# New engine orders with VectorE and GpSimd kept apart, a tensor_scalar exponent bias, stores by halves and spare TensorE products in an attention and FFN kernel

## The diff under test

- The lists of all four engines and the order of the loads are new. Some steps change engine: the centring of tile 0 goes from ScalarE to VectorE and that of tiles 1 and 3 to GpSimd; the normalising of y of tile 0 goes from GpSimd to VectorE; the smoothing for up of tile 1 goes from VectorE to GpSimd; all six weight checks are on ScalarE; "judged" now stands ahead of the last two VectorE steps.
- The exponent bias, a 128x1 product, is written as a tensor_scalar instead of a tensor_tensor.
- Every tile is stored in two halves, each as soon as its own residual sum is there; before, only the last tile was.
- Seven "warm" steps are added to TensorE's list, each a pair of products of the ones tile into a PSUM region that is not in use.
- Code for a sum in the store's DMA, which no tile used, is removed.

```diff
--- before.py
+++ after.py
@@ -20,6 +20,9 @@
+SPARE = 2
+SPARE_IN_GATE = 6
+SPARE_IN_SCORE = 7
...
 LOADS = """
-x0_half:0 x0_half:1 x:1 ctx_t:0 smooth_rows:0 other_rows:0 x:2 ctx:0 ctx_t:1 ctx_t:2 x:3 ctx:1 ctx:2 w_gate:0
-ctx_t:3 w_gate:1 ctx:3 w_up:0 w_up:1 w_down:0 w_down:1
+x0_half:0 x0_half:1 x:1 ctx_t:0 other_rows:0 smooth_rows:0 x:2 ctx_t:1 x:3 ctx:0 ctx_t:2 ctx:1 w_gate:0 ctx_t:3
+ctx:2 w_gate:1 ctx:3 w_up:0 w_up:1 w_down:0 w_down:1
 """
-LAST_HALVES = (0, 1)
-ADDED_BY_DMA = ()
+STORES = "half0:0 half0:1 half1:0 half1:1 half0:2 half1:2 half0:3 half1:3"
 DVE_ORDER = """
-x_stats0:0 x_stats1:0 x_mean:0 x_stats1:1 x_stats0:1 x_mean:1 spread_inv_gate:0 row_max:0 exp_bias:0 x_stats1:2
-spread_inv_up:0 exp_inv:0 x_stats0:2 x_mean:2 y_made0:0 y_made1:0 y_mean:0 spread_s_down:0 row_max:1 exp_bias:1
-y_var:0 spread_s_gate:0 x_stats0:3 x_t_kept0:2 exp_inv:1 x_stats1:3 x_mean:3 y_made0:1 most_up:0 row_max:2
-exp_bias:2 scale_up:0 inverse_up:0 y_made1:1 y_mean:1 most_gate:0 spread_inv_inter:0 exp_inv:2 inverse_gate:0
-y_made0:2 y_made1:2 y_mean:2 spread_s_up:0 row_max:3 exp_bias:3 y_var:2 smoothed_up:1 most_gate:1 scale_gate:1
-inverse_gate:1 exp_inv:3 most_up:1 y_made1:3 scale_up:1 y_made0:3 y_mean:3 inverse_up:1 most_gate:2 gate_made:0
-scale_gate:2 inverse_gate:2 most_up:2 up_made:0 inverse_up:2 inter_made:0 inter_clipped:0 gate_made:1
-most_gate:3 scale_gate:3 inverse_gate:3 most_inter:0 up_made:1 most_up:3 inverse_inter:0 gate_made:2
-inverse_up:3 rounded_up:3 up_made:2 inter_made:2 inter_clipped:2 most_inter:1 scale_inter:1 inverse_inter:1
-gate_made:3 most_inter:2 scale_inter:2 inverse_inter:2 up_made:3 inter_made:3 inter_clipped:3 down_scaled0:0
-down_scaled1:0 most_inter:3 down_scaled0:1 inverse_inter:3 down_scaled1:1 down_scaled0:2 res_added1:1
-down_scaled1:2 down_scaled0:3 res_added1:2 down_scaled1:3 res_added1:3 checked:3 checks_summed:0 judged:0
+x_stats0:0 x_stats1:0 x_mean:0 x_centred:0 x_stats0:1 x_stats1:1 x_mean:1 spread_s_gate:0 spread_inv_gate:0
+row_max:0 exp_bias:0 x_stats0:2 x_t_kept1:1 x_stats1:2 x_mean:2 spread_s_up:0 x_stats1:3 x_stats0:3
+spread_inv_inter:0 x_mean:3 row_max:1 exp_bias:1 exp_inv:0 y_made1:0 y_made0:0 spread_inv_up:0 y_var:0 row_max:2
+exp_bias:2 y_normed:0 exp_inv:1 exp_inv:2 y_made0:1 y_made1:1 y_mean:1 most_gate:0 scale_gate:0 inverse_gate:0
+y_var:1 row_max:3 exp_bias:3 most_up:0 scale_up:0 inverse_up:0 y_made0:2 y_made1:2 y_mean:2 q_kept_gate:0
+exp_inv:3 most_gate:1 y_var:2 y_made1:3 scale_gate:1 inverse_gate:1 y_made0:3 y_mean:3 q_kept_up:0 most_up:1
+scale_up:1 y_var:3 inverse_up:1 most_gate:2 gate_made:0 scale_gate:2 inverse_gate:2 most_up:2 spread_s_down:0
+scale_up:2 inverse_up:2 up_made:0 most_gate:3 gate_made:1 scale_gate:3 inverse_gate:3 up_made:1 most_up:3
+inter_clipped:0 scale_up:3 inverse_up:3 gate_made:2 inter_clipped:1 most_inter:0 scale_inter:0 up_made:2
+inverse_inter:0 inter_made:2 most_inter:1 inter_clipped:2 gate_made:3 q_kept_inter:0 inverse_inter:1
+most_inter:2 up_made:3 inverse_inter:2 inter_made:3 inter_clipped:3 down_scaled0:0 down_scaled1:0 most_inter:3
+down_scaled0:1 scale_inter:3 inverse_inter:3 down_scaled1:1 down_scaled0:2 res_added1:1 down_scaled1:2
+down_scaled0:3 checks_summed:0 judged:0 down_scaled1:3 res_added1:3
...
 ACT_ORDER = """
+x_t_kept1:0 x_t_kept0:0 exp_made:0 x_t_kept0:1 probs_t_kept:0 x_centred:2 x_t_kept1:2 x_t_kept0:2 exp_made:1
+probs_t_kept:1 y_squared:0 x_t_kept0:3 exp_made:2 x_t_kept1:3 probs_t_kept:2 checked:0 y_squared:1
+rounded_gate:0 exp_made:3 rounded_up:0 probs_t_kept:3 y_squared:2 checked:1 rounded_gate:1 y_squared:3
+q_kept_gate:1 rounded_up:1 silu_loaded:0 rounded_gate:2 q_kept_up:1 silu_made:0 rounded_up:2 q_kept_gate:2
+silu_made:1 rounded_gate:3 q_kept_up:2 q_kept_gate:3 silu_made:2 checked:2 q_kept_up:3 checked:3 silu_made:3
+q_kept_inter:1 rounded_inter:2 checked:4 q_kept_inter:2 rounded_inter:3 q_kept_inter:3 checked:5
 """
...
 POOL_ORDER = """
+x_rstd:0 x_centred:1 x_rstd:1 x_rstd:2 x_centred:3 x_rstd:3 y_mean:0 y_rstd:0 smoothed_gate:0 smoothed_up:0
+y_rstd:1 y_normed:1 smoothed_gate:1 smoothed_up:1 y_rstd:2 y_normed:2 smoothed_gate:2 smoothed_up:2 y_rstd:3
+y_normed:3 smoothed_gate:3 smoothed_up:3 inter_made:0 inter_made:1 smoothed_inter:0 rounded_up:3
+smoothed_inter:1 rounded_inter:0 scale_inter:1 smoothed_inter:2 rounded_inter:1 scale_inter:2 smoothed_inter:3
+res_added0:0 res_added1:0 res_added0:1 res_added0:2 res_added1:2 res_added0:3
 """
...
 PE_ORDER = """
-x_turned0:0 x_turned1:0 scored:0 x_turned1:1 x_turned0:1 probs_turned:0 attended0:0 attended1:0 scored:1
-x_turned0:2 x_turned1:2 probs_turned:1 attended0:1 scored:2 attended1:1 x_turned0:3 probs_turned:2 x_turned1:3
-attended0:2 attended1:2 scored:3 q_turned_up:0 q_turned_gate:0 probs_turned:3 attended0:3 attended1:3
-projected_gate:0 q_turned_gate:1 projected_up:0 q_turned_up:1 projected_gate:1 q_turned_gate:2 projected_up:1
-q_turned_up:2 projected_gate:2 q_turned_gate:3 projected_up:2 q_turned_inter:0 q_turned_up:3 projected_gate:3
-projected_up:3 lowered0:0 q_turned_inter:1 lowered1:0 q_turned_inter:2 lowered0:1 lowered1:1 lowered0:2
-q_turned_inter:3 lowered1:2 lowered0:3 lowered1:3 flag_summed:0
+warm:0 warm:1 warm:2 x_turned1:0 x_turned0:0 warm:3 scored:0 x_turned0:1 x_turned1:1 probs_turned:0 warm:4
+scored:1 x_turned1:2 x_turned0:2 attended1:0 attended0:0 probs_turned:1 x_turned0:3 scored:2 x_turned1:3
+attended0:1 probs_turned:2 attended1:1 scored:3 attended0:2 warm:5 attended1:2 q_turned_gate:0 probs_turned:3
+q_turned_up:0 attended1:3 attended0:3 projected_gate:0 q_turned_gate:1 warm:6 projected_up:0 q_turned_up:1
+projected_gate:1 q_turned_gate:2 projected_up:1 q_turned_up:2 projected_gate:2 q_turned_gate:3 projected_up:2
+q_turned_up:3 projected_gate:3 q_turned_inter:0 projected_up:3 q_turned_inter:1 lowered0:0 lowered1:0
+q_turned_inter:2 lowered0:1 lowered1:1 lowered0:2 q_turned_inter:3 lowered1:2 lowered0:3 lowered1:3
+flag_summed:0
 """
...
             eng.wait_ge(*made("row_max", n))
             eng.wait_ge(*made("x_rstd", n))
-            eng.tensor_tensor(exp_bias[:, t, :], row_top[:, t, :], x_neg_rstd[:, t, :],
+            eng.tensor_scalar(exp_bias[:, t, :], row_top[:, t, :], x_neg_rstd[:, t, :], None,
                               ALU.mult).then_inc(signal("exp_bias", n), 1)
 
...
-            def store(n):
...
-                if t == TILES - 1:
-
-                    for h in LAST_HALVES:
-                        sp.wait_ge(*made(f"res_added{h}", n))
-                        sp.dma_start(out[t][:, half(h)], res[:, t, half(h)]).then_inc(stored[t], 16)
-                    return
-                sp.wait_ge(*made("res_added0", n))
-                sp.wait_ge(*made("res_added1", n))
+            def store(n, h):
+                t = n % TILES
+                sp.wait_ge(*made(f"res_added{h}", n))
+                sp.dma_start(out[t][:, half(h)], res[:, t, half(h)]).then_inc(stored[t], 16)
 
+            for name, t in steps(STORES):
+                store(t, int(name[-1]))
...
+            def spare_products(n):
+
+                for _ in range(SPARE):
+                    if n < SPARE_IN_GATE:
+                        pe.matmul(gate_ps[:, 0:P], warm[:], warm[:], start=True, stop=True)
+                    elif n < SPARE_IN_SCORE:
+                        pe.matmul(warm_ps, warm[:], warm[:], start=True, stop=True)
+                    else:
+                        pe.wait_ge(*made("x_t_kept1", TILES - 1))
+                        pe.matmul(turn_ps[1][:, HALF - P:], warm[:], warm[:], start=True, stop=True)
 
...
-                "flag_summed": sum_flag,
+                "flag_summed": sum_flag, "warm": spare_products,
```

More of the change, by code:

```diff
@@ L53 @@
+inverse_inter:0 inter_made:2 most_inter:1 inter_clipped:2 gate_made:3 q_kept_inter:0 inverse_inter:1
+most_inter:2 up_made:3 inverse_inter:2 inter_made:3 inter_clipped:3 down_scaled0:0 down_scaled1:0 most_inter:3
+down_scaled0:1 scale_inter:3 inverse_inter:3 down_scaled1:1 down_scaled0:2 res_added1:1 down_scaled1:2
+down_scaled0:3 checks_summed:0 judged:0 down_scaled1:3 res_added1:3
 """
 ACT_ORDER = """
-x_centred:0 x_t_kept0:0 x_t_kept1:0 x_centred:1 exp_made:0 probs_t_kept:0 x_t_kept0:1 x_t_kept1:1 x_centred:2
@@ L56 @@
[L56 to L60, removed]
@@ L61 @@
-checked:4 checked:5
+x_t_kept1:0 x_t_kept0:0 exp_made:0 x_t_kept0:1 probs_t_kept:0 x_centred:2 x_t_kept1:2 x_t_kept0:2 exp_made:1
[3 more added lines that the diff above has]
+silu_made:1 rounded_gate:3 q_kept_up:2 q_kept_gate:3 silu_made:2 checked:2 q_kept_up:3 checked:3 silu_made:3
@@ L68 @@
-res_added0:0 scale_inter:3 res_added1:0 res_added0:1 res_added0:2 res_added0:3
+x_rstd:0 x_centred:1 x_rstd:1 x_rstd:2 x_centred:3 x_rstd:3 y_mean:0 y_rstd:0 smoothed_gate:0 smoothed_up:0
+y_rstd:1 y_normed:1 smoothed_gate:1 smoothed_up:1 y_rstd:2 y_normed:2 smoothed_gate:2 smoothed_up:2 y_rstd:3
+y_normed:3 smoothed_gate:3 smoothed_up:3 inter_made:0 inter_made:1 smoothed_inter:0 rounded_up:3
```

(37 more changed lines are left out.)

## The program it belongs to

```python
def reference(x, ctx, w_gate, s_wgate, w_up, s_wup, w_down, s_wdown, inv_gate, inv_up, inv_inter):
    def xattn(query, key):
        a = jnp.einsum('bqd,bkd->bqk', query, key)
        return jnp.einsum('bqk,bkd->bqd', jax.nn.softmax(a, axis=-1), key)

    def dynamic_quant(x, inv_smooth):            # one scale for each row
        xs = x * inv_smooth
        scale = jnp.maximum(jnp.max(jnp.abs(xs), axis=-1, keepdims=True) / 127.0, 1e-08)
        return jnp.clip(jnp.round(xs / scale), -127.0, 127.0), scale

    def quant_gemm(q, x_scale, w_q, w_scale):
        return q @ w_q.T * x_scale * w_scale[None, :]

    def ffn(x):
        x = x.astype(jnp.bfloat16)
        qg, sg = dynamic_quant(x, inv_gate)
        qu, su = dynamic_quant(x, inv_up)
        inter = jax.nn.silu(quant_gemm(qg, sg, w_gate, s_wgate)) * quant_gemm(qu, su, w_up, s_wup)
        inter = jnp.clip(inter, -10.0, 10.0).astype(jnp.bfloat16)
        qi, si = dynamic_quant(inter, inv_inter)
        return quant_gemm(qi, si, w_down, s_wdown)

    x = x + xattn(layernorm(x), ctx)
    return x + ffn(layernorm(x))
```

## Where the time went without the edit

| what | value |
|---|---|
| time of the slowest core, median of 3 runs | 81.27 us (81.17 to 81.71) |
| the profiled execution, its own time | 81.64 us |
| its span in the profile, slowest core (core 3) | 79.8 us; the cores span 77.1 to 79.8 us |
| busy: TensorE, VectorE, ScalarE, GpSimd | 62.1, 60.4, 48.0, 48.2 us |
| the chain that ended last, by engine | PE 32%, POOL 18%, DVE 13%, ACT 11%, DMA 11%, issue 6% |
| granted clock of core 3 from 10 to 16 us, in tenths of 2.4 GHz | 5, 5, 5 (9 in the slices before) |
| mean granted TensorE clock of cores 0 to 7 | 0.791, 0.813, 0.799, 0.801, 0.908, 0.955, 0.794, 0.815 |

### Profiler output for the unedited kernel

How to read it: one execution, slowest core, us unless ns; L and a number is a source line. 1 busy time by engine, 2 the same in 40 slices (tenths; PEclk the granted TensorE clock), 3 DMA queues, 4 the chain that set the end, 5 groups by cost and what they waited for, 6 DMA issues and landing times.

```text
span 79.8 us, 1067 instructions; the slowest of 8 cores (77.1 to 79.8 us)
## 1 busy us (share of the span) xinstructions
PE 62.1 (78%) x318; PEld 38.3 (48%) x318; DVE 60.4 (76%) x127; ACT 48.0 (60%) x68; POOL 48.2 (60%) x56
## 2 busy tenths in 40 slices
PE   4998059979949979966999999969999999940000
PEld 4996059937828643953353555333643534300000
DVE  3960544597997899989999579998898998998100
ACT  6135250265665089657999963496796776999000
POOL 6822040004089997999999994999771499980000
PEclk9999955579988888888888888888888888888755
DMA  1998999999999999999983000000000000769200
GB/s 22 270 152 248 288 260 371 343 306 349 343 277 345 291 316 355 349 316 357 328 283 168 21 8 0 0 0 4 0 0 0 0 0 6 314 263 373 95 12 0
DMA packets 3479, 14.84 MB, mean 186 GB/s; under 512 B 392, under 2 KB 392, under 8 KB 2696
## 3 DMA queue, kind: packets, MB, share of 16 engines
q1 hardware_dynamic: 3472, 14.76, 57.2%
HBM read 12.66 MB, written 2.10 MB: 185 GB/s over the span
## 4 chain that ended last, share of the span: by engine, by line
PE 32%; POOL 18%; DVE 13%; ACT 11%; DMA 11%; issue 6%; SPq 2%; DVEq 0%; ACTq 0%; POOLq 0%
DMA contexts<-ctx_t 11%; POOL contexts L281 8%; ACT junk_act L539 8%; PE score_ps L758 7%; PE wide_ps L828 7%; POOL yb L273 4%; PE wide_ps L771 4%; POOL y_rstd L455 3%; DVE inter_b L307 3%; PE up_ps L813 3%; PE turn_ps L746 3%; PE score_ps L813 3%; PE gate_ps L813 3%; DVE most L611 2%; PE turn_ps L784 2%
## 5 line engine op out<-in xcount | busy, mean ns | idle before, releaser
L281 POOL TENSOR_TENSOR contexts<-yb,smooth_all 128x1024 f32<-128x1024 bf16 x7 | 14.9, 2147 | 0.3
L758 PE MATMUL score_ps<-contexts,xnt 128*128 128x128 f32 x64 | 10.3, 330 | 3.1 <-DMA contexts<-ctx_t 3.1
L758 PEld LDWEIGHTS score_ps<-contexts,xnt 128*128 128x128 f32 x64 | 10.0, 242 | 5.1 <-DMA contexts<-ctx_t 3.3
L771 PE MATMUL wide_ps<-contexts,probs_t 128*128 128x512 f32 x16 | 9.2, 694 | 1.4 <-ACT probs_t L500 1.4
L611 DVE TENSOR_REDUCE most<-contexts 128x1 f32<-128x1024 f32 x8 | 9.7, 1208 | 0.7 <-POOL contexts L281 0.7
L539 ACT ACTIVATE junk_act<-w_f 128x2048 bf16<-128x2048 uint16 x5 | 9.5, 1906 | 0.2
L828 PE MATMUL wide_ps<-w_f,qi_t 128*128 128x512 bf16 x32 | 9.3, 434 | 0.1
L813 PE MATMUL gate_ps<-w_f,q_gate_t 128*128 128x512 bf16 x32 | 9.1, 434 | 0.2 <-DVE gate L633 0.2
L481 ACT ACTIVATE ys<-xs,x_mv 128x1024 f32<-128x1024 f32 x4 | 4.6, 1148 | 6.3 <-DVE x_mv L578 6.2
L445 POOL TENSOR_TENSOR x_var<-x_mv,eps 128x1 f32<-128x1 f32 x4 | 0.8, 190 | 12.2 <-DVE x_mv L578 12.2
L572 DVE BATCH_NORM_STATS2 x_st<-xs 128x6 f32<-128x512 f32 x8 | 5.2, 673 | 3.7 <-DMA xs<-x 3.7
(11 more groups left out here) (81 smaller groups left out, 125.4 us busy)
## 6 DMA issues: line engine op xcount, KB each, us to landing
contexts<-ctx_t SPq DMA_DIRECT2D x4, 512.0 KB, 10.2
contexts<-ctx SPq DMA_DIRECT2D x4, 512.0 KB, 14.0
w_f<-w_gate SPq DMA_DIRECT2D x2, 1024.0 KB, 18.9
w_f<-w_up SPq DMA_DIRECT2D x2, 1024.0 KB, 25.1
w_f<-w_down SPq DMA_DIRECT2D x2, 1024.0 KB, 28.6
xs<-x SPq DMA_DIRECT2D x3, 512.0 KB, 8.2
out<-xs SPq DMA_DIRECT2D x3, 512.0 KB, 2.7
xs<-x SPq DMA_DIRECT2D x2, 256.0 KB, 2.8
```

The lines of the kernel that those rows point to most:

```text
L281: eng.tensor_tensor(smooth[which][:, t, :], yb[:, t, :], inv[which], ALU.mult).then_inc(signal("smoothed_" + NAMES[which], n), 1)
L758: last = pe.matmul(scores, xnt[:, t, c, :], cts[:, t, c, :], start=(c == 0), stop=(c == DC - 1))
L771: pe.matmul(wide_ps[h][:], probs_t[:, t, :], cs[:, t, half(h)], start=True, stop=True).then_inc(signal(f"attended{h}", n), 1)
```

## Forecast, written ahead of the run

The prediction took TensorE to bound the kernel from about 40 us on. Its terms, 1.3 + 1.2 + 0.5 + 2.2 - 0.4 = 4.8 us, took 81.27 us to about 76.5 us, range 74.3 to 79.3 us.

## Timing with the edit

Change in run time: -5.6%.

The changed kernel takes 77.5 us (76.38 to 77.84, 4 runs) against 81.25 us (81.17 to 81.71) of the kernel before beside it: ratio 0.9435, 95% interval 0.9331 to 0.954. The profiled execution took 77.32 us, its slowest core spans 75.5 us. In some runs of either kernel one die stands at a lower clock and is slower; the ratios leave such runs out, the medians do not.

The account below looks back on a forecast made before the run.

Parts of the forecast that it names:

- the first score: Ahead of the FFN: spare pairs before it keep the clock up, so it takes less than 3.78 us; counted 1.3 us.
- the tail: End of the kernel: flag put ahead of the last two VectorE steps comes about 3 us sooner; counted 2.2 us.
- TensorE bounds the kernel from 40 us on: From about 40 us: TensorE, busy 9.88 of 10 us at clock 0.81, sets the pace; faster side engines bring little.
- Bias and other delays ahead of the FFN: Ahead of the FFN: one exponent bias saves 0.71 us on the path; with the other delays counted 1.2 us.
- The product of gate and up: In the FFN stage: shrinks from 2.55 to 0.69 us, but TensorE is full there; counted 0.5 us.
- The delay of the last sum behind the flag: End of the kernel: the earlier flag delays the last residual sum by some 0.7 us; the last store's landing sets the end.
- The clock as the rival: Full stage: spare pairs delay real products and the throttle lowers the clock, giving 82.5 us; slower by over 1%: 0.04.

## Looking back

### Why the prediction came close, and which of its steps failed

The forecast was 76.5 us with a range of 74.3 to 79.3 us. 77.5 us was measured against 81.25 us, a gain of 3.75 us where 4.8 us had been summed. The total lay in the range, and that was in part luck: two terms were over-counted on the slowest core, by about 1.1 us for the first score and 1.3 us for the tail, and the largest part of the gain was in none of them.

**The main cause.** The gain comes from a shorter chain of work on GpSimd, the second layer norm and the smoothing of all four tiles, with lists on TensorE and VectorE that feed it without waits and add little behind it, and from the earlier flag. From the first inverse deviation of y to the last smoothing that chain took 30.7 us on every core of the kernel before, whatever its clock, and takes 24.2 to 24.3 us on every core of the changed one. On the slowest cores it starts 2.0 us later, lasts 6.5 us less, what follows it up to the last down product takes 1.0 us more (17.90 to 18.92), and the tail 0.9 us less: together the 4.3 us by which the span shrank. Cut at TensorE's first gate product instead, nearly all of it (3.85 us, 24.40 to 20.55) lies ahead of the FFN stage, and that stage grew by 0.6 us (31.56 to 32.19).

Four runs bear this out. With 2.6 us of steps (two roundings and two variances) put back between the smoothings of the changed kernel, the chain took 27.1 to 27.5 us and the kernel 80.53 us, 3.0 us more. With VectorE's first product and clip put back under the last smoothings and the bias in its old form, the chain grew by at most 0.5 us, the part behind it from 18.9 to 20.4 us or more, and the kernel took 80.4 us. With TensorE's old order of scores and attention products and the old loads put back, all other lists as changed, GpSimd waited for VectorE and VectorE for the scores, the chain took 27.2 to 31.5 us, and the kernel 84.58 us. In the kernel before, with two roundings and some small steps taken out of the chain, it took 28.0 to 30.5 us, but the part behind it 21.1 us or more instead of 17.9 at most, and the kernel 82.9 us. So the shorter chain gives the gain only together with the other lists. In the changed lists the second score starts 1.9 us behind the first, not 4.2 us, since it stands ahead of the first attention product, and the statistics of tile 3 start at 17.73 us, not 22.49 us. No run takes the 6.5 us apart beyond the 2.6 us put back, nor shows what TensorE's new order would be worth with the old lists.

**"TensorE bounds the kernel from 40 us on" failed.** It was read from 9.88 us busy of 10 at a clock of 0.81. In the changed kernel the clock is full there, eight products of a projection take 1.97 us instead of 2.27, TensorE is busy 7.1 to 8.9 us of 10, and the stage is no shorter (32.19 against 31.56 us). Even before, core 5 ran it at the full clock in 31.66 us (36.09 to 67.75). Its busy time by stretch, columns TensorE, weight loads, VectorE, ScalarE, GpSimd, clock, DMA share and GB/s:

```profile
60.00:70.00 10.00, 6.39 (x29) 2.16 (x28) 9.62 (x15) 8.06 (x10) 8.44 (x7) 1.00 0.39 156
```

TensorE was full because the slower clock stretched it to about the length that GpSimd and VectorE set. From GpSimd's last smoothing to the last down product the kernel before took 17.9 us on its cores at 0.81 and 17.6 us on the two at full clock there, so the lowered clock cost 0.3 us in that part. Who sets the length, the two runs above show: steps put back on GpSimd, or VectorE's product and clip put back under it, lengthened the stage to 36.1 and 35.3 us on the slowest core.

**The first score and the spare pairs, counted as 1.3 us, failed.** The first score of the slowest core takes 3.68 us as before (3.78). Without the pairs the changed kernel took 77.31 us, within about 1 us of it. Put alone into the kernel before, they gave 0.9 us (80.22 against 81.07 us), since more cores passed the first score at full clock. The slowest core sets the time, and in the profiles of all three kernels it was one whose clock had fallen at the first score.

**Bias and other delays ahead of the FFN, counted as 1.2 us, were mis-sized.** The bias went from 0.87 to 0.21 us as forecast, but the part ahead of the FFN shrank by 3.85 us, through the GpSimd chain and the order of the scores, which the sum did not contain. In the kernel before, with GpSimd's chain cleared and the bias and the first product and clip taken apart, that part fell from 24.5 to 23.0 us, and the kernel still took 82.69 us.

**The product of gate and up, counted as 0.5 us,** had a right mechanism: a VectorE operation under a long GpSimd one is stretched. Its price is larger than the term in a tight list: product, clip and old bias put back cost 2.9 us, most of it through the clip (2.10 us on seven of eight cores) and little through the product (1.03 to 1.07 us there). Taken out of the old lists with other repairs it gained nothing: VectorE's list then left it idle, 6.88 us busy of 10 on the slowest core. The Trainium skill, GPSIMD Engine Reference, section Specifications, says that GpSimd shares its SBUF interfaces with VectorE, with contention for VectorE instructions that have two SBUF inputs or run in a two-port mode. The traces agree on the first case: the two-input product took 2.55 us under a smoothing and 0.69 us elsewhere. The one-input clip took 2.10 us against 0.29 us, which would be the second case; no trace shows the mode an instruction ran in, and the bias as a tensor_scalar was never stretched (0.21 to 0.22 us).

**The tail, counted as 2.2 us, held in its mechanism and was mis-sized.** The flag came 7.1 us earlier (67.55 against 74.65 us), 3.7 us of it against the last down product, where 3 us had been forecast, and the landing of the stores took its place as the end, as forecast. From the last down product to the end it was 9.13 us and is 8.26 us, 0.9 us less (1.2 us in the mean of the eight cores); with the checks and the flag late again, all else as changed, 9.49 us and 78.68 us of time. The store queue then waits 3.8 us for TensorE at the end of the program, behind the flag. The delay of the last sum behind the flag, put at 0.7 us, shows as 0.65 us: the last sum ends 2.37 us behind the last product, before 1.72 us. But 0.44 us of that is the sum itself, 1.34 us instead of 0.90 us.

**The clock as the rival.** In the 20 runs of the kernel before that the ratios of the experiments use, cores at a mean clock of 0.955 or more span 76.32 us in the mean (20 cores), those under 0.85 span 78.26 us (82 cores). In the two such runs of the changed kernel the former span 73.38 us (12 cores) and the latter do not occur. So 2.9 us remain at like clock, and by subtraction about 1 us of the gain goes with the clock. Most of the clock's price lies at the first score: in the profile before it ends at 12.56 us on the core that stayed at full clock and at 14.10 us or later on the others, while the FFN stage is no shorter there (31.7 us against 30.4 to 31.6 us). Why the cores of the changed kernel do not settle at 0.81 stays open: without the spare pairs they did not either, and with the old order of scores and the old loads put back four of them did.

### What to carry to other kernels

A busy share of 99% on an engine whose clock is lowered is no proof that it bounds the stage; look at a core that ran the same stage at the full clock, and compare the length of the stage, not the share. A chain with little idle time that lasts the same on every core, whatever the clock (30.7 us here), points to the engine that sets the pace. Where fixed lists feed each other, cutting one engine's list or its collisions can gain nothing, or lose, until the neighbours' lists are moved with it, while in a fitted schedule 2.6 us of steps put back cost 3.0 us, and a product and a clip of 1 us put back in the wrong place, with the bias in its old form, 2.9 us; so judge such a change by segments between common events, and cut them at the engine that sets the pace. A one-input VectorE operation can be stretched by GpSimd as much as a two-input one: the clip by 1.8 us, the product by 1.9 us.

### What the runs showed of the hardware that was not expected

- The way from the flag to the end of the program is not free: the store queue waited 3.2 to 4.0 us for TensorE behind it on the eight cores of the kernel before, 2.3 to 5.4 us on those of the changed kernel with the flag late, and 0.2 us where the flag stood ahead of the last sums.
